# Gathering the gelus, pattern products and score pairs of an iteration between its two attentions

## The chip, the cores and the metric

The program runs on one core of a Trainium2 chip. Its time is the device time in microseconds (us) of one execution. Three runs of the kernel before gave 8908.90, 8930.07 and 8934.11 us, with a median of 8930.07 us. The core has a matrix engine (PE, with its weight loads as PEld), a vector engine (DVE), an activation engine (ACT), a general engine (POOL) and a queue that starts the DMAs (SP). Each works through its own list of instructions in order, and they wait for one another by semaphores.

## The reference

The input is 32 sequences of 512 tokens by 256 channels. Two layers follow each other, each with an attention and a second part, all with a residual sum and a layer norm ahead.

```python
x = x + L0_attn(layernorm(x))   # 16 heads of 16; q, k from a gelu of low-rank and rotary parts; causal softmax
x = x + L0_ffn(layernorm(x))    # sigmoid router, top 2 of 8 experts: 4 gated MLPs, identity, relu; plus a 4-tap causal conv
x = x + L1_attn(layernorm(x))   # 16 heads of 16, plain q, k, v; softmax over all 512 keys
x = x + L1_ffn(layernorm(x))    # below
# L1_ffn
acts   = gelu(einsum('bsd,nd->bsn', x, input_patterns)).mean(axis=1)   # 2048 patterns, mean over the tokens
...                                                                    # top-k, two small products, top-k
output = broadcast(out_per_seq, (B, S, d_model))                       # one row per sequence, added to all its tokens
```

So layer 0 needs a gelu for its projections, layer 1's second part needs a gelu over 2048 x 512 values for each sequence, and both attentions need an exponential. The router and the gated MLPs use a tanh.

## The kernel before, in words

The loop runs 34 turns. It is a pipeline over sequences: in one turn, layer 0's attention works on one sequence, layer 1's attention on another, and the norms, projections, experts and pattern products on sequences at other stages. A turn's work is a list of items, `ORDER`, made by `order()` (line 119), and every engine walks through the same list and does its own part of each item. So the order of the list is the order on each engine.

The frame of the list is 64 steps, numbered k = 0 to 63. Steps 0 to 31 are layer 0's attention and steps 32 to 63 are layer 1's. Each step has one item "t" (line 1078): for one pair of heads and one block of 128 keys, PE makes the transposed scores in a pair of PSUM banks, and ACT turns them into probabilities by an exponential (line 655). After two such steps one item "pv" (line 1009) multiplies the probabilities by the values. In layer 0 the scores are causal, so later key blocks are narrower and carry a mask product (lines 1064, 1082).

The exponential has to have the largest score of each row taken off. These maxima come from a second kind of score product, the item "s" (line 1060): PE makes the scores of one head pair and 128 queries against all keys, and DVE reduces them to a maximum (line 828). After eight "s" items an item "m" turns the maxima (PE line 1098, ACT line 671), and SP writes them as extra rows into `q_stack` (line 563), from where the "t" products of that group of heads take them. In the kernel before, each step has one "t" and one "s", the "s" being ten steps ahead (`LEAD = 10`).

"t" and "s" share four PSUM banks, two for each item, in the order of the list. A product may start when the item that last held its banks has been read:

```python
RING_BANKS = {"att": range(0, 4), "rest": range(4, 7)}
```

All other items share three banks. They stand in the two lists `REST` (line 100), one for each half of the turn, each with a weight, and `order()` spreads them over the 32 steps of that half by weight. The ones that the change touches are:

- "fills" 0 to 7: each is two blocks of 128 patterns (PE line 1032, weights `wf`), each followed by a gelu on ACT that also sums over the tokens (line 687).
- "c", "qc", "kc": layer 0's low-rank projections with a gelu (line 692). "low_c" splits the result on DVE into a high and a low part. "qr", "qs", "kr", "ks" are the rotary parts (DVE line 771 and after), "turned" their gelus (line 696), "split" the split of q and k on DVE (lines 918, 920) with a store to `qk_dram` by SP (line 523), "v 0" layer 0's values.
- "stats", "var", "xh", "turn": the steps of a layer norm and the transposes after it. "y" and "o" are an attention's output projection. "g", "u", "hid", "down", "router", "route", "conv", "relu", "simple" are layer 0's experts.
- "h" and "n": copying out the heads' sums (line 664) and dividing by the softmax's sum (DVE lines 840, 845).

"load" (lines 548, 555) is an item of SP: when the last "t" of one layer's half of the heads has been made, twelve DMAs write the q and k of the other layer into that half of `q_stack` and `k_stack`. The first "s" of those heads waits for them:

```python
if (pr, qt) == (0, 0):
    wait_for(pe, stacked[hf], b, 24 if hf == layer else 12)
```

An activation function needs its table in ACT. The exponential and the gelu are in different tables, so wherever ACT's list goes from one to the other an `ACT_TABLE_LOAD` stands in it. The tanh, copies and scaled copies bring no load.

After the loop come a short block for the last sequence and the selection of patterns (lines 1208 to 1572), which the change does not touch.

Of the kernel before, what the change touches and what calls it, by code (L numbers as in the profile page):

```python
# [79 lines left out]
LEAD = 10  # L80
# [6 lines left out]


def lead_of(k):

    s = (k + LEAD) % STEPS
    return ("s", s // 32, s % 32 // 16, s % 16 // 4, s % 4)


def group_of(G):
# [8 lines left out]
    + [(("v", 1, 0), 2), (("res",), 0), (("v", 1, 1), 2), (("var", 3), 3), (("xh", 3), 2), (("turn", 3), 3), (("x_load",), 0),  # L104
       (("xr_load",), 0), (("fills", 0), 4), (("stats", 0), 2), (("var", 0), 3), (("fills", 1), 4), (("xh", 0), 3),
       (("res_load",), 0), (("turn", 0), 4), (("bias", 0), 0), (("c",), 3), (("low_c",), 3), (("fills", 2), 3), (("qc",), 1),
# [3 lines left out]
     (("xh", 1), 3), (("turn", 1), 4), (("taps",), 0), (("logits",), 2), (("g", 0), 2), (("router",), 1), (("u", 0), 2),  # L110
     (("hid", 0), 2), (("fills", 3), 4), (("route",), 4), (("g", 1), 2), (("u", 1), 3), (("down", 0), 3), (("hid", 1), 2),
     (("fills", 4), 4), (("g", 2), 2), (("u", 2), 3), (("down", 1), 3), (("hid", 2), 2),
     (("fills", 5), 4), (("g", 3), 2), (("u", 3), 3), (("down", 2), 3), (("hid", 3), 2),
     (("fills", 6), 4), (("down", 3), 2), (("conv",), 2)]
    + [(("relu", t), 1) for t in range(TT)] + [(("fills", 7), 4), (("simple",), 2)],
)


def order():

    marks = {}
    for G in range(8):
        lay, hf, g = group_of(G)
        marks.setdefault((8 * G - 2) % STEPS, []).append(("m", lay, hf, g))
        marks.setdefault((8 * G + 9) % STEPS, []).append(("h", lay, hf, g))
        marks.setdefault((8 * G + 11) % STEPS, []).append(("n", lay, hf, g))
        if G % 2 == 0:

            marks.setdefault((8 * G + 16) % STEPS, []).append(("load", 1 - lay, hf))
    items = []  # L130
    for half, rest in enumerate(REST):
        total, said, left = sum(w for _, w in rest), 0.0, list(rest)
        for k in range(32 * half, 32 * half + 32):
            items += [step_of(k), lead_of(k)]
            if k % 2 == 0:
                u = (k // 2 - 1) % 32
                items.append(("pv", *group_of(u // TT), u % TT))
            items += marks.get(k, [])
            while left and said + left[0][1] / 2 <= total * (k % 32 + 1) / 32:
                said += left[0][1]  # L140
                items.append(left.pop(0)[0])
        items += [i for i, _ in left]
    return items
# [113 lines left out]
def build_layers(nc, top, sem, acts_sum, ident, x, wpack, wff, cpack, rpack, rope, out):  # L257

    with ExitStack() as ctx:
# [128 lines left out]
        stack_free = sem("stack_free")  # L388
# [129 lines left out]
        def _(sp):  # L518
            with sp.Fori(0, TURNS) as b:
# [6 lines left out]
                for here, (kind, *i) in enumerate(ORDER):  # L526
# [4 lines left out]
                    elif kind == "split":  # L531
                        hf, k = i
                        wait_for(sp, qk_lo_made, b, 2 * hf + k + 1)
                        if (hf, k) == (0, 0):

                            wait_for(sp, stacked[1], b, 12)
                        store_qk(0, hf, k)
                    elif kind == "load":
# [4 lines left out]
                        sp.sem_inc(stack_free, 1)  # L543
# [25 lines left out]
                    elif kind == "res":  # L569
                        wait_for(sp, biased, b, 1)  # L570
                        wait_for(sp, res_loaded, b, 0)
                        sp.dma_start(res_dram, xr[:, :, :]).then_inc(res_stored.sem, SEM_DMA)
                    elif kind == "x_load":
                        new = b % B
                        wait_for(sp, x_stored, b, 1)
# [997 lines left out]
```

## Time and profile before

| what | value |
|---|---|
| median of three runs | 8930.07 us |
| profiled execution: its own time | 8910.7 us |
| profiled execution: span | 8908.9 us |
| PE busy | 7302.5 us (82%) |
| DVE busy | 4927.3 us (55%) |
| ACT busy | 4300.2 us (48%) |
| POOL busy | 1116.2 us (13%) |
| mean granted TensorE clock | 0.827 |

[...] The lines of the profile group instructions by source line; a row's bracket gives the idle time of the engine just before it and what ended that.

### The profile page before, as it was taken

Reading aid. Unit: us, or ns where it says so; the run is one execution under the profiler, and the core shown is the slowest. Engines: PE = TensorE matmul, PEld = TensorE weight load, DVE = VectorE, ACT = ScalarE, POOL = GpSimd, SP = SyncE. Lnnn points to the kernel's source line nnn. Section 1 sums busy time; section 2 is a strip of 40 time slices with the busy share of each in tenths; the row PEclk is TensorE's granted clock in tenths of the full one; section 3 lists DMA queues with packets and bytes.
Section 4 is the critical chain, followed back from the end, with each engine's and each line's share of the span. In section 5 each row is a group of like instructions: output and inputs, shape, how many; then the busy total and the mean of one; then the engine's idle time right before and its main releaser. Section 6 shows DMA issues by size and latency. Waiting matters only on the chain. (4 is left out here: it accounts for less than half of the span.)

```text
span 8908.9 us, 117527 instructions
## 1 busy us (share of the span) xinstructions
PE 7302.5 (82%) x37009; PEld 3710.9 (42%) x37009; DVE 4927.3 (55%) x8724; ACT 4300.2 (48%) x6027; POOL 1116.2 (13%) x876
## 2 busy tenths in 40 slices
PE   7888888888888888888888888888888888888711
PEld 3444444444444444444444444444444444444300
DVE  5555555555555555555555555555555555555578
ACT  3555455554555545555544555455555545554400
POOL 2011111111110111111111011111111111011100
PEclk8888888888888888888888888888889888887855
DMA  3222222222222222222222222222222222222212
GB/s 89 61 58 46 61 57 46 50 55 59 60 54 61 53 51 58 54 46 56 53 61 59 55 60 45 61 58 49 46 60 54 61 60 54 60 54 50 80 58 94
DMA packets 288895, 513.65 MB, mean 58 GB/s; under 512 B 35856, under 2 KB 91664, under 8 KB 287632
## 3 DMA queue, kind: packets, MB, share of 16 engines
q1 hardware_dynamic: 288144, 504.43, 25.5%
q8 instruction: 375, 6.14, 0.3%
q14 instruction: 376, 3.08, 0.1%
HBM read 303.22 MB, written 196.61 MB: 56 GB/s over the span
## 5 line engine op out<-in xcount | busy, mean ns | idle before, releaser
L828 DVE TENSOR_REDUCE neg_max<-ring 128x2 f32<-128x1024 f32 (+3 forms) x2176 | 2220.7, 1021 | 2432.8 <-PE ring L1064 1579.0
L655 ACT ACTIVATE probs<-ring 128x1024 f32<-128x1024 f32 (+3 forms) x2176 | 1876.3, 862 | 1920.5 <-PE ring L1078 996.8
L1078 PE MATMUL ring<-q_stack,k_stack 50*128 50x512 f32 (+3 forms) x4352 | 1112.0, 507 | 888.8 <-ACT probs L655 691.8
L1009 PE MATMUL o_bank<-probs,values 128*32 128x512 f32 (+3 forms) x8712 | 1234.5, 645 | 2.9 <-PEq L1197 2.9
L1032 PE MATMUL ring<-xt,wf 128*128 128x512 f32 x2240 | 1184.0, 677 | 0.7 <-ACT xt L1240 0.7
L1060 PE MATMUL ring<-k_stack,q_stack 48*128 48x512 f32 (+3 forms) x4352 | 1032.5, 471 | 179.5 <-DVE neg_max L828 170.3
L1078 PEld LDWEIGHTS ring<-q_stack,k_stack 50*128 50x128 f32 x4352 | 452.4, 204 | 1742.3 <-ACT probs L655 896.0
L607 POOL TENSOR_TENSOR rstd<-var_eps,half_neg 128x4 f32<-128x4 f32 x136 | 138.1, 1016 | 4913.1 <-DVE var_eps L883 4913.1
L1032 PEld LDWEIGHTS ring<-xt,wf 128*128 128x128 f32 x2240 | 466.9, 220 | 684.3 <-issue 567.7
L687 ACT ACT_TABLE_LOAD x272 | 349.0, 1283 | 757.2 <-PE ring L1032 757.2
L993 PE MATMUL ring<-xt_hi,wh 128*128 128x512 f32 x1224 | 604.0, 493 | 39.6 <-ACT probs L655 39.6
L1060 PEld LDWEIGHTS ring<-k_stack,q_stack 48*128 48x128 f32 x4352 | 462.2, 209 | 414.8 <-DVE neg_max L828 277.4
L655 ACT ACT_TABLE_LOAD x442 | 567.1, 1283 | 54.6 <-PEq L492 39.4
L993 PE MATMUL ring<-xt_lo,wh 128*128 128x512 f32 x1224 | 545.1, 445 | 0.0
L993 PE MATMUL ring<-xt_hi,wl 128*128 128x512 f32 x1224 | 539.3, 441 | 0.0
L623 POOL TENSOR_TENSOR full<-full,cols 128x512 f32<-128x512 f32 (+3 forms) x340 | 355.5, 1046 | 26.7
L993 PEld LDWEIGHTS ring<-xt_hi,wh 128*128 128x128 f32 x1224 | 261.6, 214 | 221.8 <-ACT probs L655 110.4
L1082 PE MATMUL ring<-mask_k,identb 128*128 128x128 bf16 x2176 | 353.8, 252 | 0.0
L1064 PE MATMUL ring<-mask_q,identb 128*128 128x128 bf16 x2176 | 342.9, 245 | 0.0
L671 ACT ACTIVATE max_rows_sb<-ring 8x512 fp32r<-8x512 f32 x272 | 159.0, 584 | 364.6 <-PE ring L1098 364.6
L639 POOL TENSOR_TENSOR moe<-moe 128x1024 f32<-128x1024 f32 x34 | 79.7, 2345 | 2015.3 <-ACT moe L725 2015.3
L687 ACT ACTIVATE ring<-ring 128x512 f32<-128x512 f32 x544 | 318.5, 586 | 4.3 <-PE ring L1032 1.3
(195 smaller groups left out, 9419.3 us busy)
## 6 DMA issues: line engine op xcount, KB each, us to landing
qk_dram<-qk SPq DMA_DIRECT2D x272, 512.0 KB, 2.8
q_stack<-qk_dram SPq DMA_DIRECT2D x816, 128.0 KB, 4.8
k_stack<-qk_dram SPq DMA_DIRECT2D x816, 128.0 KB, 7.2
out<-x_in SPq DMA_DIRECT2D x35, 512.0 KB, 2.9
res_dram<-xr SPq DMA_DIRECT2D x34, 512.0 KB, 3.5
x_in<-in_x SPq DMA_DIRECT2D x34, 512.0 KB, 3.5
xr<-in_x SPq DMA_DIRECT2D x34, 512.0 KB, 5.3
x_in<-res_dram SPq DMA_DIRECT2D x34, 512.0 KB, 3.2
```

The costliest lines, as they stand in the source:

```text
L623: nc.gpsimd.tensor_tensor(out_, in0, in1, how).then_inc(conv_step.sem, 1)
L655: nc.scalar.activation(probs[:, u % 2, 2 * jp:2 * jp + 2, q0:S], pair(use)[:, :, q0:S], ACT.Exp, scale=SCALE).then_inc(freed(use), 1)
L671: nc.scalar.activation(max_rows_sb[:, :], bank(use)[0:8, :], ACT.Copy).then_inc(freed(use), 1)
L687: nc.scalar.activation(bank(use), bank(use), ACT.Gelu, accum_out=acts_sum[:, use[1], bass.ds(b, 1)]).then_inc(freed(use), 1)
L828: nc.vector.tensor_reduce(neg_max[:, hf, g, qt, :, at], pair(use)[:, :, 0:keys], AX.X, ALU.max, negate=True).then_inc(freed(use), 1)
L993: last = nc.tensor.matmul(dst, l, r, start=n == 0, stop=n == len(terms) - 1)
L1009: last = nc.tensor.matmul(o_bank[32 * j:32 * j + 32, q0:S], values[:, layer, kt, h * VW:h * VW + 32], probs[:, u % 2, j, q0:S], start=kt = ...
L1032: last = nc.tensor.matmul(dst, wf[:, cc, n * P:(n + 1) * P], xt3[:, cc, :], start=cc == 0, stop=cc == CC - 1)
L1060: last = nc.tensor.matmul(pair(use)[:, side, 0:keys], q_stack[r, hf, pr, qt * P:(qt + 1) * P], k_stack[r, hf, pr, 0:keys], start=True, sto ...
L1064: last = nc.tensor.matmul(pair(use)[:, side, qt * P:keys], identb[:, :], mask_q[:, :], start=False, stop=True)
L1078: last = nc.tensor.matmul(pair(use)[:, side, q0:S], k_stack[r, hf, pr, kt * P:(kt + 1) * P], q_stack[r, hf, pr, q0:S], start=True, stop=no ...
L1082: last = nc.tensor.matmul(pair(use)[:, side, q0:q0 + P], identb[:, :], mask_k[:, :], start=False, stop=True)
```

## The change

The list `ORDER` is made anew. `LEAD` is gone: the "s" items are taken from one stream, and a table says how many stand in each step. A third list, `BETWEEN`, stands after step 31, so that the list now has a stretch between the two attentions in which there is no "t".

```diff
-LEAD = 10
-def lead_of(k):
-    s = (k + LEAD) % STEPS
-    return ("s", s // 32, s % 32 // 16, s % 16 // 4, s % 4)
...
+BETWEEN = ("pv", "load", "c", "s", "s", "low_c", "f", "s", "h", "s", "qc", "kc", "s", "f", "n", "split00", "s", "split01", "s",
+           "qr", "f", "s", "qs", "s", "kr", "f", "s", "ks", "s", "f", "s", "turned0", "turned1", "s", "v0", "f", "s",
+           "split10", "split11", "s", "v1", "f", "s", "s", "f", "s", "s", "s", "s", "s")
+SCORES = {0: 1, **{k: 1 for k in range(5, 21)}, **{k: 1 for k in range(22, 32)}, **{k: 1 for k in range(52, 64)}, 56: 2, 59: 2, 62: 2}
+FIRST = TT * PAIRS - 1
...
+    stream = iter([s % STEPS for s in range(FIRST, FIRST + STEPS)])
+    owed = []
+    def score():
+        s = next(stream)
+        if s % 8 == 7:
+            owed.append(("m", *group_of(s // 8)))
+        return ("s", s // 32, s % 32 // 16, s % 16 // 4, s % 4)
...
-            items += [step_of(k), lead_of(k)]
+            items.append(step_of(k))
+            due = bool(owed)
+            for _ in range(SCORES.get(k, 0)):
+                items.append(score())
...
+            for what in BETWEEN:
+                due = bool(owed)
+                items.append(score() if what == "s" else ("fills", next(fills)) if what == "f" else named.get(what, (what,)))
+                if due:
+                    pay()
...
+                            sp.sem_inc(passed, 1)
                             wait_for(sp, stacked[1], b, 12)
```

The 64 "s" items of a turn now stand as follows: 27 in steps 0 to 31 (17 of layer 0 and 10 of layer 1), 22 in the stretch between (layer 1), none in steps 32 to 51, and 15 in steps 52 to 63 (layer 0). Before, each half had 32. All eight "fills", "c" to "ks", "turned", "split" and "v 0" stand in the stretch. In the lists of the rest, what is left keeps its sequence, spread over the 32 steps of its half: "v 1", "var 3", "xh 3" and "turn 3" come later in layer 0's half, "x_load" and "xr_load" with them. Five more semaphore increments of SP stand between two waits of one item; they count nothing that anything waits for.

The first place is ACT's list around the pattern products. In the kernel before, "fills 0" stands in step 16: line 655 is the exponential, 687 the gelu of a pattern block, 664 the copy of the heads.

```order
L655 ACTIVATE probs<-ring 128x1024
L468 REGISTER_ALU
L687 REGISTER_ALU
L687 ACT_TABLE_LOAD
L687 ACTIVATE ring,acts_sum<-ring 128x512
L468 REGISTER_ALU
L687 ISA
L687 ACTIVATE ring,acts_sum<-ring 128x512
L468 REGISTER_ALU
L655 ACT_TABLE_LOAD
L655 ACTIVATE probs<-ring 128x1024
```

In the changed kernel the same gelus (line 720) stand behind the gelu of "c" (line 725), and the exponential is line 688.

```order
L725 ACT_TABLE_LOAD
L725 ACTIVATE moe<-ring,cols 128x512
L497 REGISTER_ALU
L720 REGISTER_ALU
L720 ACTIVATE ring,acts_sum<-ring 128x512
L497 REGISTER_ALU
L720 ISA
L720 ACTIVATE ring,acts_sum<-ring 128x512
L478 REGISTER_ALU
L497 REGISTER_ALU
L697 ACTIVATE heads<-o_bank 128x512
L497 REGISTER_ALU
```

A load stood ahead of each block of gelus and behind it; now the next load is the one ahead of layer 1's first exponential. In a turn ACT's list had 25 loads and has 3.

The second place is PE's list in layer 1's attention. In the kernel before, at step 44: 1016 turns the heads ("n"), 1078 is "t", 1060 is "s", 1009 is "pv", 1032 a pattern block.

```order
L1016 MATMUL ring<-ident,heads 128x128 x4
L449 REGISTER_ALU
L1078 MATMUL ring<-q_stack,k_stack 128x512 x2
L449 REGISTER_ALU
L1060 MATMUL ring<-k_stack,q_stack 128x512 x2
L1009 MATMUL o_bank<-probs,values 32x512 x4
L449 REGISTER_ALU
L1032 MATMUL ring<-xt,wf 128x512 x2
L449 REGISTER_ALU
L1032 MATMUL ring<-xt,wf 128x512 x2
```

In the changed kernel, at steps 36 to 39, with "t" as line 1111 and "pv" as line 1042:

```order
L1111 MATMUL ring<-q_stack,k_stack 128x512 x2
L478 REGISTER_ALU
L1042 MATMUL o_bank<-probs,values 32x512 x4
L1111 MATMUL ring<-q_stack,k_stack 128x512 x2
L478 REGISTER_ALU
L1111 MATMUL ring<-q_stack,k_stack 128x512 x2
L478 REGISTER_ALU
L1042 MATMUL o_bank<-probs,values 32x512 x4
L1111 MATMUL ring<-q_stack,k_stack 128x512 x2
```

The "s" and the pattern blocks are gone from there, so that two "t" items that follow each other hold the two pairs of banks in turn.

The third place is the end of the stretch between on PE, in the changed kernel alone: 1065 is a pattern block, 1093 is "s", 1111 the first "t" of layer 1, 1131 an "m".

```order
L1065 MATMUL ring<-xt,wf 128x512 x2
L478 REGISTER_ALU
L1093 MATMUL ring<-k_stack,q_stack 128x512 x2
L478 REGISTER_ALU
L1093 MATMUL ring<-k_stack,q_stack 128x512 x2
L478 REGISTER_ALU
L1093 MATMUL ring<-k_stack,q_stack 128x512 x2
L478 REGISTER_ALU
L1093 MATMUL ring<-k_stack,q_stack 128x512 x2
L478 REGISTER_ALU
L1093 MATMUL ring<-k_stack,q_stack 128x512 x2
```

Five "s" items now stand one behind the other there, with nothing else between them, and layer 1's first "t" behind them.

## Rows read from the trace of the kernel before

**Rows 1.** Line 655 on ACT: count, duration ns min/median/max, first and last start
```profile
L655 ACT ACTIVATE probs<-ring x2176: 356/1023/1032, 40.8 to 8378.6; 128x1024 f32<-128x1024 f32 x124, 128x768 f32<-128x768 f32 x25, 128x256 f32<-128x256 f32 x25, 128x512 f32<-128x512 f32 x24
```
**Rows 2.** Stretches: start:end, length, busy by engine (instructions), granted clock, DMA share, GB/s
```profile
40.77:8381.00 8340.23, 7173.52 (x36656) 3651.73 (x36656) 4510.74 (x8364) 4277.09 (x5983) 1090.38 (x850) 0.84 0.26 55
3479.71:3496.01 16.30, 15.99 (x74) 6.50 (x74) 9.03 (x23) 5.95 (x8) 3.37 (x2) 0.51 0.52 72
3537.27:3602.31 65.04, 57.60 (x256) 27.17 (x256) 30.35 (x51) 35.83 (x50) 3.32 (x2) 0.79 0.26 63
3617.29:3725.58 108.29, 91.74 (x472) 45.22 (x474) 62.49 (x114) 61.54 (x87) 24.37 (x20) 0.92 0.15 26
```
**Rows 3.** Who waited for whom on PE: us in total, times, longest us
```profile
PE ring L1078 <- ACT probs L655: 691.8, 513, 2.7
PE ring L1060 <- DVE neg_max L828: 170.3, 201, 4.3
PE ring L1078 <- DMA q_stack<-max_rows_sb: 119.1, 70, 2.1
PE ring L1021 <- DVE merged L845: 94.5, 34, 2.8
```
**Rows 4.** ACT's table loads by line: count, busy us, mean ns, idle before and releaser
```profile
L655 ACT ACT_TABLE_LOAD x442 | 567.1, 1283 | 54.6 <-PEq L492 39.4 <-issue 7.0
L687 ACT ACT_TABLE_LOAD x272 | 349.0, 1283 | 757.2 <-PE ring L1032 757.2
L692 ACT ACT_TABLE_LOAD x102 | 130.9, 1283 | 1.8
L696 ACT ACT_TABLE_LOAD x34 | 43.6, 1283 | 0.6
```
**Rows 5.** ACT in time at a "fills" of layer 0's half: start, length, instruction
```profile
4033.43 1.28 ACT L687 ACT_TABLE_LOAD   x1 [3.60 <-PE ring L1032]
...
4036.03 1.28 ACT L655 ACT_TABLE_LOAD   x1
4037.32 1.02 ACT L655 ACTIVATE probs<-ring 128x1024 f32<-128x1024 f32 x1
```
**Rows 6.** PE in time at the same place
```profile
4029.65 5.40 PE L1032 MATMUL ring<-xt,wf 128*128 128x512 f32 x8
...
4038.40 0.44 PE L1078 MATMUL ring<-q_stack,k_stack 50*128 50x384 f32 x2 [2.06 <-ACT probs L655]
```
**Rows 7.** PE in time at a "fills" of layer 1's half
```profile
3671.37 0.50 PE L1078 MATMUL ring<-q_stack,k_stack 50*128 50x512 f32 x2 [0.88 <-ACT probs L655]
3672.00 0.51 PE L1060 MATMUL ring<-k_stack,q_stack 48*128 48x512 f32 x2
3672.43 1.07 PE L1009 MATMUL o_bank<-probs,values 128*32 128x512 f32 x8
3673.43 3.70 PE L1032 MATMUL ring<-xt,wf 128*128 128x512 f32 x8
3677.06 0.50 PE L1078 MATMUL ring<-q_stack,k_stack 50*128 50x512 f32 x2
3677.40 0.40 PE L1060 MATMUL ring<-k_stack,q_stack 48*128 48x512 f32 x2
...
3678.14 0.48 PE L993 MATMUL ring<-xt_hi,wh 128*128 128x512 f32 x1
...
3681.10 0.50 PE L1078 MATMUL ring<-q_stack,k_stack 50*128 50x512 f32 x2
```
**Rows 8.** The maximum of a full score pair on DVE
```profile
L828 DVE TENSOR_REDUCE neg_max<-ring 128x2 f32<-128x1024 f32 x1360 | 1659.0, 1220 | 1335.8 <-PE ring L1060 836.6 <-PE ring L1064 487.0
```
**Rows 9.** SP issuing one load of q and k, in time: start, length, instruction
```profile
3659.41 2.68 SPq L548 DMA_DIRECT2D q_stack<-qk_dram  x6
3662.13 2.78 SPq L555 DMA_DIRECT2D k_stack<-qk_dram  x6
```
**Rows 10.** DMA issues on the page: count, KB each, median us to landing
```profile
k_stack<-qk_dram SPq DMA_DIRECT2D x816, 128.0 KB, 7.2
```

More of the change, by code:

```diff
@@ L115 @@
-    + [(("relu", t), 1) for t in range(TT)] + [(("fills", 7), 4), (("simple",), 2)],
-)
-def order():
[L121 to L129, printed above, removed]
-    items = []
+    + [(("v", 1, 0), 2), (("res",), 0), (("v", 1, 1), 2), (("var", 3), 3), (("xh", 3), 3), (("turn", 3), 4), (("x_load",), 0),
+       (("xr_load",), 3), (("stats", 0), 2), (("var", 0), 3), (("bias", 0), 0), (("xh", 0), 3), (("res_load",), 0),
+       (("turn", 0), 2)],
@@ new lines @@
+    [(("y", 0, 0), 2), (("y", 0, 1), 3), (("o", 0, 0), 2), (("o", 0, 1), 2), (("var", 1), 3),
+     (("xh", 1), 3), (("turn", 1), 4), (("taps",), 0), (("logits",), 2), (("g", 0), 2), (("router",), 1), (("u", 0), 3),
+     (("hid", 0), 2), (("g", 1), 2), (("route",), 3), (("u", 1), 3), (("down", 0), 3), (("hid", 1), 2),
+     (("g", 2), 2), (("u", 2), 3), (("down", 1), 3), (("hid", 2), 2), (("g", 3), 2), (("u", 3), 3), (("down", 2), 3),
+     (("hid", 3), 3), (("down", 3), 2), (("conv",), 2)] + [(("relu", t), 1) for t in range(TT)] + [(("simple",), 2)],
+)
@@ L133, in order @@
         for k in range(32 * half, 32 * half + 32):
-            items += [step_of(k), lead_of(k)]
-            if k % 2 == 0:
+            items.append(step_of(k))
+            due = bool(owed)
+            for _ in range(SCORES.get(k, 0)):
+                items.append(score())
+            if k % 2 == 0 and k != 32:
                 u = (k // 2 - 1) % 32
                 items.append(("pv", *group_of(u // TT), u % TT))
[L138 to L141, printed above, removed]
-        items += [i for i, _ in left]
+            if k % 16 == 0 and k != 32:
+                items.append(("load", 1 - (k // 16 - 1) % 4 // 2, (k // 16 - 1) % 2))
+            if due:
+                pay()
+            if k != 33 and k % 8 == 1:
+                items.append(("h", *group_of((k // 8 - 1) % 8)))
+            if k != 35 and k % 8 == 3:
+                items.append(("n", *group_of((k // 8 - 1) % 8)))
+            said = rest_until(left, said, total, (k % 32 + 1) / 32)
+        items += [i for i, _ in left]
+        if half == 0:
+            fills = iter(range(FT // 2))
+            named = {"pv": ("pv", 0, 1, 1, TT - 1), "load": ("load", 1, 1), "h": ("h", 0, 1, 1), "n": ("n", 0, 1, 1),
+                     "v0": ("v", 0, 0), "v1": ("v", 0, 1), "turned0": ("turned", 0), "turned1": ("turned", 1),
+                     **{f"split{hf}{k}": ("split", hf, k) for hf in range(2) for k in range(2)}}
+            for what in BETWEEN:
+                due = bool(owed)
+                items.append(score() if what == "s" else ("fills", next(fills)) if what == "f" else named.get(what, (what,)))
+                if due:
+                    pay()
+    assert next(stream, None) is None and not owed
     return items
@@ L570, in _ @@
                         wait_for(sp, biased, b, 1)
+                        sp.sem_inc(passed, 1)
                         wait_for(sp, res_loaded, b, 0)
@@ L575, in _ @@
                         wait_for(sp, x_stored, b, 1)
+                        sp.sem_inc(passed, 1)
                         wait_for(sp, xh_made, b, 2 * TT)
```

21 lines of the change are left out of this document (11 added, 10 removed), and 3 rows, old and new, of the table REST.

## The prediction

> **What bounds the kernel now.** I read four views, in this order. The instructions of line 655 give the frame: the exponentials run from 40.8 to about 8381 us, so the 34 turns take 8340 us, 245.3 us each, and 528 us after them (the span is 8908.9) stay as they are [rows 1]. The stretches show what a turn is made of. PE is busy 7173.5 of these 8340 us, DVE 4510.7, ACT 4277.1, so PE is idle for only 34.3 us a turn, and no other engine is near its limit [rows 2]. [...] The list of waits then says where the 34.3 us are: 20.3 us a turn (691.8 over 34) are "t" products that wait for an exponential to free their banks, in 15 waits a turn; 5.0 us wait for a maximum on DVE, 3.5 us for the row maxima's DMA, 2.8 us for the merged heads ahead of "y" [rows 3]. Last, the table loads: 442 + 272 + 102 + 34 = 850, 25 a turn, of 1.283 us each [rows 4].
>
> Put together: PE is the engine that matters, it works through its list in order, and most of its idle time is ACT being late with an exponential.
>
> **The change part by part, for a turn.**
>
> Table loads. 25 become 3, so ACT saves 22 x 1.283 = 28.2 us. What PE sees of this is less. At a "fills" of layer 0's half the gelu's load starts when the first pattern block is ready, the exponential's load stands behind the second gelu, and its exponential starts at 4037.32 [rows 5]; PE's next "t" waits 2.06 us for it [rows 6]. At a "fills" of layer 1's half the same happens on ACT, but PE goes from the block to "t", "s" and on through twelve expert products without a wait [rows 7]. So the loads cost PE between 6 us (2.06 at the three "fills" of layer 0's half, nothing elsewhere) and 28.2 us (every load in the way). Of the 20.3 us, an ordinary hand-over is 0.88 us [rows 7]; with four of these a turn taken off, about 17 us are the loads'. I take -17, the value nearest the row of waits.
>
> Ordinary hand-overs. In layer 1's half no "s" stands in steps 32 to 51, so "t" products hold the two bank pairs in turn, and PE makes the next one while ACT still reads the last. That ends the 0.88 us waits there: -3, between 0 and -4.
>
> Restarts. Where PE has waited, the "t" after it takes 0.63 us to the next product (3671.37 to 3672.00), in a running stream 0.34 (3677.06 to 3677.40) [rows 7]. Some twenty waits a turn go, which is 20 x 0.29 = 5.8; I take -4, between 0 and -6, since new waits come.
>
> Row maxima and merged heads. "m" stood two steps ahead of its first "t"; now it stands three or more steps ahead, or has a part of the stretch behind it. Nearly all of the 3.5 us go: -3.4, between 0 and -3.5. "n 0 1 1" now stands in the stretch with most "fills" behind it, so "y 0" finds its heads merged: -2.8, at worst 0.
>
> Work that is only moved. Pairs, blocks and projections cost PE the same products wherever they stand. The stretch holds eight "fills" at 3.63 (from 3673.43 to 3677.06), 29 us; "c", four rotary products at 1.48 each (twelve products of 512 take 3678.14 to 3681.10, so six take 1.48), 7.4 us; 22 "s" at 0.34, 7.5 us; with the small ones about 48 us [rows 7]. DVE has 22 x 1.22 = 26.8 us of maxima in it [rows 8]; as long as its rope, splits and values take less than 21 us more, PE is the longer engine there. Only at its end, where five "s" stand bare, does DVE set the pace: 5 x (1.22 - 0.34) = 4.4 us, part of it under the start of layer 1: +3, at most 4.4 if it is this alone.
>
> Loads of q and k. This is the new wait. A load takes 5.5 us on SP to issue [rows 9], and the last DMA lands 7.2 us after [rows 10]: 12.7 us. Before, six steps, with a "fills" or the projections among them, lay between each load and the first "s" of its heads, and no row of waits names it. Now "load 0 0" stands at step 48 and its "s" at step 52. From the "t" that releases it to that "s", PE has five "t" at 0.34, two "pv" at 1.00 (3672.43 to 3673.43), "u 1", "down 0", "g 2" and "u 2" at 1.48 and a turn of heads, about 10 us [rows 7]. So PE waits some 3 us there, and behind it wait the next "t" and "pv", since PE's list is in order, and with them ACT. "load 0 1" (steps 0 to 5) is close to its cover, the other two are covered by the projections or by six steps of layer 0. I take +3, between 0 and +8.
>
> SP's list. The stores of "split", the loads and the "m" DMAs come in a new order, but each waits for work that its reader is steps behind; five more increments cost nothing that PE sees, and SP idles most of the turn: 0.
>
> Clock. In steps 0 to 5 the rows show PE busy for 15.99 of 16.30 us and yet a clock of 0.51; in layer 0's later steps, with three "fills" and the projections, 0.79; in layer 1's steps from 36 on, 0.92 [rows 2]. [...] A block that met the low level took 5.40 us instead of 3.63 [rows 6, 7]. All eight together should run at the upper level, worth about three times 1.8, -5. But layer 0's later steps lose their "fills" and projections. Their PE time is 57.6 us; less three blocks at 5.4 and the projections (8.9 us at the upper level, some 10 here) that leaves 31, and from 0.79 to 0.68 this grows by 5 us. I take 0, between -8 and +15.
>
> [...]
>
> Sum: -17 - 3 - 4 - 3.4 - 2.8 + 3 + 3 + 0 = -24.2 us a turn, 34 turns: -823 us. The profiled execution's own time is 8910.7 us (0.2% under the median of 8930.07), so 8088, and I say 8090 us. With the terms at half their spread the gain is between 15 and 33 us a turn: 7790 to 8400 us is this case's own range.
>
> **The rivals.**
>
> The stretch between is bound by hand-overs. PE and DVE alternate: an "s" needs a free bank pair, a projection needs DVE's split or rope before the next one, and each costs PE another 0.88 us wait. For 22 pairs that is 19 us, 16 more than I took, so a gain of 8 us a turn: 8640 us. For it: PE's waits for DVE are already 201 in number [rows 3], and DVE's maxima alone are 26.8 us of a stretch of 48, with its other items on top. Against: between most pairs stands a block of 3.6 us that waits for ACT alone.
>
> All of PE's idle time goes. If layer 1's half runs as PE can and q and k land in time, the 34.3 us of idle [rows 2] and some restarts go, less the 3 us at the end of the stretch: 37 us a turn, 7650 us. For it: ACT then has 28 us less to do. Against: "route", "hid" and the layer norms remain chains through three engines.
>
> Layer 1's attention loses its clock. This is the one that ends slower. Its steps from 36 on keep 91.7 us of PE time, less five "fills" (18.2) and 17 "s" (5.8), 67.7 us at 0.92 [rows 2, 7]. [...] At a clock c the same work takes 67.7 x 0.92 / c: at 0.68 it has eaten the 24 us, from there on the kernel is slower, and at 0.6 it takes 104 us, 36 more: 12 us a turn lost, 9320 us. For it: steps 0 to 5, at 0.51 with much the same mix. [...]
>
> That it does not do what it says is ruled out by the lists: three loads stand in ACT's list for a turn.
>
> **How the numbers follow.** My forecast has a chance of 0.56, the hand-overs 0.18, all idle gone 0.16, the lost clock 0.08, and 0.02 remain for gains and losses that cancel. A measurement here tells 0.3% (27 us) from no change; the first three cases are all faster than that: 0.90 faster, 0.02 within, 0.08 slower. The range that holds 8 in 10 reaches into both neighbours and leaves out the slow one: 7600 to 8650 us.
>
> **What would show it.** Right: 102 table loads; waits of "t" on the exponential down from 20 us to under 6 us a turn; no wait of "t" on the row maxima; a wait of "s" on `q_stack` or `k_stack` of some microseconds at step 52; a stretch without exponentials of about 50 us with a clock near 1.0 and PE busy nearly throughout; layer 1's half at 0.85 or more. Wrong: layer 1's half under 0.7 (the slow rival), a stretch of more than 60 us with PE waiting for DVE (the small gain), or waits for q and k above 8 us a turn.

## The result and the profile after

The changed kernel takes 8702.08 us (median of four, 8688.92 to 8715.25), the kernel before, on the same chip, 8919.49 us. The ratio is 0.9759, with a 95% interval of 0.9728 to 0.9791. It is faster, as forecast, but by 217 us and not by 823, and 8702 lies above the range of 7600 to 8650.

These are stretches of the changed kernel, with the columns of [rows 2] (the clock is the share of full speed that was granted): the whole loop from the first exponential to the end of the last, then one turn (the fifteenth) in pieces: steps 0 to 21, 22 to 30, the stretch between with step 31's end, and layer 1's steps 32 to 39, 40 to 47, 48 to 55, 56 to 63.

```profile
40.95:8159.04 8118.09, 7105.82 (x36648) 3613.77 (x36648) 4589.61 (x8364) 3324.66 (x5235) 1095.63 (x850) 0.84 0.27 57
...
3395.52:3451.11 55.59, 51.04 (x356) 27.83 (x354) 31.39 (x71) 23.58 (x37) 4.40 (x3) 0.93 0.48 95
3451.11:3477.97 26.86, 23.54 (x110) 9.73 (x110) 15.65 (x28) 8.15 (x15) 3.33 (x2) 0.56 0.20 61
3477.97:3545.70 67.73, 58.64 (x188) 29.02 (x188) 40.38 (x52) 19.81 (x45) 0.00 (x0) 0.88 0.27 63
3545.70:3561.74 16.04, 14.31 (x92) 7.99 (x92) 7.18 (x22) 10.61 (x13) 1.02 (x1) 0.86 0.01 2
3561.74:3584.55 22.81, 20.75 (x94) 9.98 (x90) 10.42 (x22) 10.96 (x15) 21.04 (x18) 0.78 0.04 11
3584.55:3604.14 19.59, 17.48 (x114) 9.67 (x112) 12.37 (x27) 10.60 (x13) 0.18 (x1) 1.00 0.53 70
3604.14:3629.48 25.34, 19.77 (x140) 10.70 (x138) 16.95 (x29) 14.02 (x22) 2.34 (x1) 0.98 0.10 22
```

A turn went from 245.3 to 238.8 us (8118.09 / 34). PE's idle time, the length less its busy time, fell from 34.3 us a turn [rows 2] to 29.8, and its busy time by 2.0. ACT's busy time fell by 28.0 us a turn (4277.09 to 3324.66), which the table loads explain:

```profile
L688 ACT ACT_TABLE_LOAD x68 | 87.2, 1283 | 103.7 <-issue 63.5 <-PEq L521 39.6
L725 ACT ACT_TABLE_LOAD x34 | 43.6, 1283 | 0.6
```

So 102 loads are left of 850 [rows 4], and the change does what it says. What stands in the place of the idle time that they caused is in PE's waits, to be laid beside [rows 3] (us in total, times, longest):

```profile
PE ring L1131 <- DVE max_parts L787: 262.2, 169, 3.1
PE ring L1093 <- DVE neg_max L861: 159.3, 279, 2.8
PE ring L1026 <- DVE moe L981: 122.5, 68, 4.4
PE ring L1111 <- ACT probs L688: 103.2, 213, 1.5
PE ring L1093 <- DMA k_stack<-qk_dram: 72.4, 46, 2.5
PE ring L1111 <- issue: 68.9, 29, 3.1
PE ring L1026 <- DVE xt_lo L934: 62.7, 68, 1.3
PE ring L1093 <- ACT probs L688: 59.5, 101, 0.9
...
PE o_bank L1042 <- ACT heads L697: 44.6, 37, 1.4
...
PE o_bank L1042 <- ACT probs L688: 30.2, 34, 0.9
```

"t" (line 1111) waits for exponentials 103.2 us where it waited 691.8, and its wait for the row maxima's DMA and "y"'s for the merged heads, 119.1 and 94.5 us before, are gone. The first row is new: "m" (line 1131) waits for DVE, 7.7 us a turn. So is the third: products of layer 0's experts, which stand in layer 1's half of the turn, wait 3.6 us a turn for a bank that DVE has not read.

Where "m" waits is seen in the stretch between, on PE (start, length, instruction, idle time before it):

```profile
3501.64 0.60 PE L1131 MATMUL ring<-ident,max_parts 128*8 128x128 f32 x4 [3.08 <-DVE max_parts L787]
...
3530.05 0.60 PE L1131 MATMUL ring<-ident,max_parts 128*8 128x128 f32 x4 [1.83 <-DVE max_parts L787]
```

and on DVE ahead of the first of these waits:

```profile
3498.80 0.42 DVE L951 CAST qk<-full 128x512 fp32r<-128x512 f32 x1
3499.25 0.69 DVE L953 TENSOR_TENSOR qk<-full,qk 128x512 fp32r<-128x512 f32 x1
3499.86 1.22 DVE L861 TENSOR_REDUCE neg_max<-ring 128x2 f32<-128x1024 f32 x1
3501.20 0.18 DVE L785 CAST max_parts<-neg_max 128x16 fp32r<-128x16 f32 x1
3501.41 0.18 DVE L787 TENSOR_TENSOR max_parts<-neg_max,max_parts 128x16 fp32r<-128x16 f32 x1
```

In the list "split00" stands ahead of an "s", and "m" behind it, with only "split01", which has no part on PE, between them. DVE works through the split (0.42 + 0.69), then this pair's maximum (1.22), then makes "m"'s operand. PE reaches "m" at once and stands there for 3.08 us, with the next pair, the rotary products and a pattern block behind it that need none of this. The stretch takes 67.7 us in place of the 50 forecast.

### The profile page after: what moved, and what is told of

Its sections match the earlier page's. It is cut to its first block and busy times, and to the rows that moved or that the text cites. A ratio compares the mean times of both kernels' runs of the same rounds, so it can differ in the third digit from the quotient of the medians.

```text
span 8689.8 us, 116949 instructions
## 1 busy us (share of the span) xinstructions
PE 7235.5 (83%) x37009; PEld 3672.5 (42%) x37009; DVE 5007.1 (58%) x8724; ACT 3347.8 (39%) x5279; POOL 1121.5 (13%) x876
## 3 DMA queue, kind: packets, MB, share of 16 engines
q14 instruction: 376, 3.08, 0.2%
## 5 line engine op out<-in xcount | busy, mean ns | idle before, releaser
L861 DVE TENSOR_REDUCE neg_max<-ring 128x2 f32<-128x1024 f32 (+3 forms) x2176 | 2195.9, 1021 | 1577.4 <-PE ring L1093 1060.5
L1111 PE MATMUL ring<-q_stack,k_stack 50*128 50x512 f32 (+3 forms) x4352 | 1126.8, 520 | 223.8 <-ACT probs L688 103.2
L1093 PE MATMUL ring<-k_stack,q_stack 48*128 48x512 f32 (+3 forms) x4352 | 1058.8, 496 | 294.3 <-DVE neg_max L861 159.3
L1042 PE MATMUL o_bank<-probs,values 128*32 128x512 f32 (+3 forms) x8712 | 1194.6, 627 | 77.8 <-ACT heads L697 44.6
L1065 PE MATMUL ring<-xt,wf 128*128 128x512 f32 x2240 | 1056.6, 616 | 0.7 <-ACT xt L1273 0.7
L1065 PEld LDWEIGHTS ring<-xt,wf 128*128 128x128 f32 x2240 | 430.6, 200 | 483.6 <-issue 469.0
L1131 PE MATMUL ring<-ident,max_parts 128*8 128x128 f32 x1088 | 211.2, 330 | 262.2 <-DVE max_parts L787 262.2
L873 DVE RECIPROCAL recips<-ring 128x16 f32<-128x16 f32 x272 | 69.1, 254 | 476.0 <-PE ring L1049 475.9
L1042 PEld LDWEIGHTS o_bank<-probs,values 128*32 128x32 f32 x8712 | 185.5, 117 | 325.7 <-issue 145.0
L1097 PE MATMUL ring<-mask_q,identb 128*128 128x128 bf16 x2176 | 319.2, 230 | 0.0
```

The costliest lines, as they stand in the source:

```text
L861: nc.vector.tensor_reduce(neg_max[:, hf, g, qt, :, at], pair(use)[:, :, 0:keys], AX.X, ALU.max, negate=True).then_inc(freed(use), 1)
L1042: last = nc.tensor.matmul(o_bank[32 * j:32 * j + 32, q0:S], values[:, layer, kt, h * VW:h * VW + 32], probs[:, u % 2, j, q0:S], start=kt = ...
L1065: last = nc.tensor.matmul(dst, wf[:, cc, n * P:(n + 1) * P], xt3[:, cc, :], start=cc == 0, stop=cc == CC - 1)
L1093: last = nc.tensor.matmul(pair(use)[:, side, 0:keys], q_stack[r, hf, pr, qt * P:(qt + 1) * P], k_stack[r, hf, pr, 0:keys], start=True, sto ...
L1097: last = nc.tensor.matmul(pair(use)[:, side, qt * P:keys], identb[:, :], mask_q[:, :], start=False, stop=True)
L1111: last = nc.tensor.matmul(pair(use)[:, side, q0:S], k_stack[r, hf, pr, kt * P:(kt + 1) * P], q_stack[r, hf, pr, q0:S], start=True, stop=no ...
```

## The experiments

The reading to test (theory A) is that the table loads were worth what the forecast said, and that the new order gives most of it back, through PE's waits for DVE at a few items and through the clock that TensorE loses with them. The rival (theory B): the loads never were worth 17 us a turn, or waits only move from item to item. (In the recorded texts TensorE is PE and VectorE is DVE.) Every kernel was timed against the kernel before on its own chip, where that took 8851 to 8919 us; the ratio is the measure. A turn is the loop's length over 34, from one traced execution of each kernel, so that turns of kernels from different chips can differ by up to 2 us for that alone (68 us over 34).

### e1_no_gelu_table and e5_after_no_gelu_table: the loads alone, and the order alone

The kernel before, and the changed kernel, with a tanh in the place of each gelu of the loop (they compute a tanh there), so that the loads for the gelus vanish and no item moves. One load a turn is left in both. The tanh of a pattern block takes 582 ns on the mean in e1, the gelu took 586 in the kernel before.

```diff
-nc.scalar.activation(bank(use), bank(use), ACT.Gelu,
+nc.scalar.activation(bank(use), bank(use), ACT.Tanh,
```

> The kernel before, in its own order, with a tanh in the place of every gelu of the loop (the results are those of a tanh): the tanh needs no other table than the exponential, so the 25 table loads a turn go and nothing moves. Theory A (the loads were worth what PE's waits for the exponential said, and the changed order gives most of it back in new waits): 15 to 22 us a turn less, 8170 to 8410 us, well under the changed kernel's 8702. Rival B (the loads were largely covered, and their going is worth about what the change gained): 4 to 8 us a turn, 8650 to 8780 us.

> The changed kernel's order, with a tanh in the place of every gelu of the loop, so that its three or so table loads per turn vanish as well (it computes a tanh instead of the gelu). Beside the kernel before with the same edit (8365 us, 228.4 us a turn) it shows the order alone. Theory A, the gathered order loses TensorE's clock in the attention that it thins out and adds waits of m and of layer 1's experts on VectorE: 235 to 238 us a turn, 8580 to 8690 us, with the half-clock steps 22 to 31 still at a granted clock near .6, so the order by itself costs 200 to 320 us and the loads alone had carried the gain. Theory B, the order is neutral or good by itself and what is missing went to the loads' remainder: no slower than 8400 us.

Measured: e1 8365.45 us, ratio 0.9441 (0.9374 to 0.9508); e5 8715.82 us, 0.9827 (0.9784 to 0.9870). The loop and the leading waits of e1:

```profile
41.81:7803.34 7761.53, 6782.79 (x36652) 3488.39 (x36656) 4482.63 (x8364) 3211.94 (x5167) 1090.79 (x850) 0.89 0.28 59
```
```profile
PE ring L1060 <- DVE neg_max L828: 374.5, 337, 5.9
...
PE ring L1078 <- ACT probs L655: 286.1, 397, 1.9
```

and of e5:

```profile
40.64:8176.71 8136.07, 7117.85 (x36648) 3634.89 (x36648) 4598.04 (x8363) 3235.95 (x5167) 1095.62 (x850) 0.84 0.27 56
```

In the order before, the loads are worth 245.3 - 228.3 = 17.0 us a turn between the two traces, and 15.0 by the medians on e1's chip (8874.78 us for the kernel before): the low end of theory A's 15 to 22, and near the forecast's -17. But only 5.5 of the 17.0 is PE's idle time: the waits for exponentials fall by 11.9 us and those for maxima rise by 6.0. The other 11.5 us are PE's busy time, at a clock of 0.89 in place of 0.84 with the same products. In the new order taking two of the last three loads out as well brings nothing (239.3 us a turn). So the change has all that the loads had to give, and its order by itself costs 239.3 - 228.3 = 11.0 us a turn (10.1 by the two ratios). Of the 11.0, PE's idle time is only 1.2: the waits that the order brings are little more than those it takes away. The other 9.9 are busy time, 7117.85 us against 6782.79 with the same products, at a clock of 0.84 in place of 0.89. Theory B's first form falls; e5 came 26 us above theory A's range, with its steps 22 to 30 at 0.56 as theory A had it.

### e4_fills_alone: gelus, products and projections gathered, the score pairs left one per step

```diff
-SCORES = {0: 1, **{k: 1 for k in range(5, 21)}, ...}
-FIRST = TT * PAIRS - 1
+SCORES = {k: 1 for k in range(64)}
+FIRST = 10
```

with the "s" taken out of `BETWEEN`.

> One part of the change alone: all gelus, pattern products and layer 0's projections in the stretch between, but the score maxima one in each step as before (ten steps ahead), none in the stretch. Theory A: the stretch takes 45 to 52 us instead of 68, since no m and no bare s stand in it, and layer 1's half 95 to 105 instead of 86, since its t and s share the banks again: 8450 to 8700 us in all, with PE's wait of m for DVE under 2 us a turn. Rival B (what counts is that the loads go, the maxima's place does not matter): 8690 to 8720 us.

Measured: 8814.57 us, ratio 0.9936 (0.9908 to 0.9965), a miss for both. The loop and the longest wait:

```profile
40.95:8274.47 8233.52, 7153.64 (x36648) 3643.91 (x36648) 4470.77 (x8363) 3319.77 (x5235) 1089.34 (x850) 0.82 0.27 56
```
```profile
PE ring L1093 <- DVE neg_max L861: 446.2, 461, 5.2
```

With as few loads as the changed kernel, it saves 0.6%, 1.7 us a turn. Theory A's parts came: in the fifteenth turn the stretch takes 47.2 us, layer 1's half 97.2, and "m" waits for DVE 0.4 us in the whole loop. The time did not, since steps 0 to 21, which theory A left out, take 68.6 us there in place of 55.6. Beside e1, which has the pattern blocks spread over the attentions, a turn is 13.9 us longer: 3.0 of it idle time (the wait above is 374.5 in e1), 10.9 busy time, at 0.82 in place of 0.89. So the blocks had been work that PE did while DVE reduced a pair, and most of what their going cost shows as clock. Moving the pairs, the rest of the change, then brought the other 1.8%.

### e2_m_later, e3_bank_route, e11_experts, e12_spread: one part of the order at a time

All four are the changed kernel with items moved. e2: "m" a pattern block or a "t" later, so that DVE has time for its operand.

```diff
+    later(("m", 1, 0, 1), ("fills", 2))
+    later(("m", 1, 1, 0), ("fills", 6))
+    later(("m", 1, 1, 1), ("t", 1, 0, 0, 0, 1))
+    later(("m", 0, 0, 1), ("t", 0, 0, 0, 1, 0))
```

e3 and e11 both put the heads' turn "n" behind "u 0"; e3 puts "route" ahead of "hid 0", e11 behind "u 1". The edit of e11:

```diff
-     (("hid", 0), 2), (("g", 1), 2), (("route",), 3), (("u", 1), 3), (("down", 0), 3), ...
+     (("hid", 0), 2), (("g", 1), 2), (("u", 1), 3), (("route",), 3), (("down", 0), 3), ...
...
+    items.remove(("n", 1, 0, 0))
+    items.insert(items.index(("u", 0)) + 1, ("n", 1, 0, 0))
```

e12 spreads the stretch's pairs in twos and threes behind pattern blocks, with two bare ones at its end:

```diff
-           "split10", "split11", "s", "v1", "f", "s", "s", "f", "s", "s", "s", "s", "s")
+           "split10", "split11", "s", "v1", "s", "f", "s", "s", "s", "f", "s", "s")
```

> The changed kernel with four of the eight m items (the turned maxima) moved behind the next pattern products or the next step, so that PE does not stand at an m right behind the last s of its group. Theory A: PE's wait of its m transposes for DVE, 262 us in all (7.7 us a turn), falls below 2 us a turn and the turn gets 4 to 8 us shorter: 8430 to 8570 us. Rival C (DVE sets the pace of the stretch, and a wait that leaves m comes back at the next s): 8670 to 8710 us, with the wait of s for DVE up by as much.

> The changed kernel with u 0 ahead of the n that stood before it in layer 1's attention, so that u 0 does not get the bank that g 0 still holds, and with the router's choice (route) ahead of hid 0. Theory A: the wait of PE's products for DVE's gates at steps 43 and 48, 3.5 us a turn, falls by 2 to 3 us, and the turn by 2 to 4: 8565 to 8635 us. Rival C (waits move to the next product): 8680 to 8710 us.

> The changed kernel (8702 us) with the order of layer 1's experts alone put right: the second expert's u ahead of the route, and n behind the first u. Theory A (TensorE's waits for a bank behind VectorE's long pieces are the new cost of the order, and each can be taken away by itself): the 3.5 us a turn of waits on VectorE's moe go, half clock in the steps 43 to 50 falls with them, together 4 to 7 us a turn, 8460 to 8570 us. Theory B (the waits move on): 8620 to 8710 us.

> The changed kernel with the stretch alone in another order: the score pairs in twos and threes behind the pattern products, two bare ones at its end in place of five; the m products stand where the change puts them, behind the score pair that completes their group's next. Theory A (in the stretch the m products' wait for VectorE's row maxima and the bare pairs are the cost): the stretch falls from 68 to 62 to 65 us, 8560 to 8650 us, and some of the m waits of 4.9 us stay, since a pair right ahead of an m still gives VectorE a 1.2 us reduction first. Theory B (the number of row maxima in the stretch sets its length, whatever their order): 67 to 69 us, 8680 to 8730 us.

| kernel | us | ratio (95%) | us a turn |
|---|---|---|---|
| changed | 8702.08 | 0.9759 (0.9728 to 0.9791) | 238.8 |
| e2, "m" later | 8557.88 | 0.9635 (0.9565 to 0.9705) | 235.1 |
| e3, "n" and "route" early | 8617.03 | 0.9705 (0.9636 to 0.9774) | 237.6 |
| e11, "n" and "route" later | 8530.86 | 0.9644 (0.9609 to 0.9680) | 233.4 |
| e12, pairs spread | 8629.99 | 0.9719 (0.9673 to 0.9766) | 238.0 |

PE's waits in e2 and e3:

```profile
PE ring L1103 <- DVE neg_max L871: 237.5, 301, 5.3
PE ring L1036 <- DVE moe L991: 174.8, 68, 4.4
...
PE ring L1141 <- DVE values L809: 43.1, 34, 1.3
PE ring L1141 <- DVE max_parts L797: 35.5, 41, 1.3
...
PE ring L1141 <- DVE full L814: 28.4, 34, 0.8
```
```profile
PE ring L1035 <- DVE qk L1000: 195.2, 34, 6.2
```

In e2 "m" waits 1.0 us a turn for its operand and 2.1 for banks that DVE holds (`values`, `full`), 3.1 in place of 7.7; nearly as much comes back at the maxima (+2.3) and at the experts (+1.5), so both of its theories are half right. e3 takes the experts' wait and makes a new one of 5.7 us, since the first expert's split ("hid 0") then stands behind the route; e11 has neither row, and its gain is 3 us a turn by the ratio, 5.4 between the traces. In e12 "m" waits 8.5 us a turn in place of 7.7. Its time lies in theory A's range, on a chip where the kernel before takes 8851 us, but its stretch in theory B's (68.3 us in the fifteenth turn): spreading the pairs alone gives the stretch nothing. The intervals of e3 and e12 overlap the changed kernel's, those of e2 and e11 do not.

### e7_reordered and e9_route_tail: the parts together

e7 has e2's moves, "n" behind "u 0", and the pairs in twos. e9 is e7 with "route" behind "u 1", and the stretch as in e12, so that e9 is e2, e11 and e12 together.

> The changed kernel with three moves: the m products of layer 1 and one of layer 0 later, behind fills or a t (as in the run e2_m_later); n behind the first product that needs no bank of it; and in the stretch the score pairs spread in twos behind the pattern blocks, with three bare ones at its end in place of five. Theory A (new waits on VectorE are a large part of what is missing): the stretch falls from 68 to 57 to 60 us, the m and expert waits from 11 us a turn to under 3, and the time to 8400 to 8530 us. Theory B (waits only move, since the clock and VectorE's row maxima bind): 8540 to 8640 us, with the wait of s on the row maxima up by as much as the others fall.

> The run e7_reordered (8377 us, 230.3 us a turn) with two more moves: the route, ten us of small VectorE work, behind the second expert's u in place of ahead of it (step 48, where down's product waits 5.4 us a turn for a bank that VectorE frees only after the route), and two bare score pairs at the stretch's end in place of three. Theory A (the waits on VectorE are real time of TensorE): the wait in step 48 goes to under 1 us and 4 to 6 us of the turn with it, 8180 to 8260 us. Theory B (VectorE has that work to do in any case, and the next product of the experts waits for it): the wait moves to down 1 or to the next g, and the time stays at 8330 to 8400 us.

Measured: e7 8377.36 us, ratio 0.9438 (0.9398 to 0.9477); e9 8195.73 us, 0.9195 (0.9180 to 0.9211). e7 is a little under theory A's range, with the stretch at 58.7 us as expected, and e9 within its own. In e7 one large wait is left that theory A had expected to go; its row in the list, its place on PE, and what DVE does there (the route begins at line 836; 992 and 998 read the second expert's banks):

```profile
PE ring L1037 <- DVE moe L992: 182.3, 34, 5.7
```
```profile
3441.38 0.58 PE L1037 MATMUL ring<-wh,qk 128*128 128x256 f32 x1 [5.32 <-DVE moe L992]
```
```profile
3430.54 1.01 DVE L836 TENSOR_SCALAR r_score<-r_tanh 128x32 f32<-128x32 f32 x1
...
3440.64 0.69 DVE L992 SCALAR_TENSOR_TENSOR moe<-moe,ring 128x512 f32<-128x512 f32 x1
```

The route holds DVE for 10 us, and the bank that "down 0" needs is read behind it. In e9 the bank is read first, and that row is gone. Its loop and its largest waits on DVE:

```profile
41.79:7674.20 7632.41, 6810.51 (x36648) 3505.71 (x36648) 4572.49 (x8364) 3291.25 (x5235) 1096.26 (x850) 0.88 0.29 60
```
```profile
PE ring L1104 <- DVE neg_max L872: 173.0, 262, 5.3
...
PE ring L1142 <- DVE max_parts L798: 33.0, 39, 1.3
```

"m" waits 1.0 us a turn for its operand now. e9 takes 5.6 us a turn off e7's 230.1 (224.5); the wait it removed was 5.4. Of the 5.6, 2.1 are idle time (the wait for `k_stack`, 46.3 us in all before, is 84.2) and 3.5 busy time. Against the changed kernel e9 saves 14.3 us a turn, though e2, e11 and e12 by themselves save 1.2, 1.2 and 0.4 points of the ratio, together 2.8, and e9 5.6. One wait taken away alone brought others on PE's list, in e2 2.3 us a turn more at the maxima, in e3 a new one of 5.7 behind the route; with the large ones away together, in e9, the clock is higher too, 0.88 for 0.84, and PE's busy time falls by 8.7 us of the 14.3. Of e9's two moves the tail was not run by itself. e9 is the fastest kernel of this study.

### e6_pads and e10_two_early: the clock in steps 22 to 30

In the changed kernel these steps run at 0.56; in the kernel before, steps 16 to 32 ran at 0.79 [rows 2]. e6 adds two products of constants ahead of each of ten pairs there, which the pair overwrites. e10 is e9 with two of the stretch's pattern products moved behind step 25's "t", and its pairs closed up.

```diff
+                        if layer == 1 and hf == 0 and 4 * pr + qt < 10:
+                            for side in range(2):
+                                nc.tensor.matmul(pair(use)[:, side, :], wh[:, 0:P], wh[:, 0:S], start=True, stop=True)
```
```diff
+    at = items.index(step_of(25)) + 1
+    items[at:at] = [("fills", 0), ("fills", 1)]
```

> The changed kernel with twenty more products a turn: ahead of each of the ten score pairs of layer 1 that stand in the steps 22 to 31, two 128x512 products of constant operands into the banks that the pair then overwrites. It is 20 x .22 = 4.4 us more work a turn at full clock, 8.8 at half. Theory A (those steps run at half clock since TensorE has too little to do in them): the granted clock of steps 22 to 31 rises from about .6 to over .85, and the 8.2 us that half clock adds there fall by 5 or more, so the turn gets no longer in spite of the added work: 8600 to 8720 us. Theory B (the clock there has nothing to do with how full TensorE is): the clock stays and the turn grows by 4 to 9 us: 8840 to 9000 us.

> The run e9_route_tail with two of the stretch's eight pattern products taken out of it and put behind the t of step 25, in the steps whose granted clock is .5 to .6; it brings one more pair of table loads a turn. It fills those steps with work that is needed in any case, where e6_pads filled them with products that nobody uses. Theory A (the clock there follows TensorE's work, and half clock costs time): clock of steps 25 to 30 over .8, the half-clock excess of 7 us there under 4, the turn 1 to 5 us shorter than e9's in spite of the loads. Theory B (these steps are paced by hand-overs between the engines, so a higher clock only lengthens the waits, as in e6_pads, where the steps took 28.4 us in place of 26.3): clock up, and the turn 0 to 4 us longer than e9's.

Measured: e6 8831.66 us, ratio 0.9943 (0.9919 to 0.9967); e10 8484.56 us, 0.9518 (0.9503 to 0.9534). These steps in e6, then these steps and the stretch in e9 and in e10:

```profile
3507.82:3535.84 28.02, 23.67 (x128) 11.02 (x128) 15.05 (x27) 8.06 (x15) 3.33 (x2) 0.82 0.18 57
```
```profile
3254.97:3281.67 26.70, 23.52 (x110) 9.73 (x110) 15.65 (x28) 8.15 (x15) 3.32 (x2) 0.56 0.21 61
3281.67:3341.91 60.24, 55.82 (x189) 27.79 (x190) 39.80 (x52) 19.69 (x45) 0.00 (x0) 0.91 0.30 71
```
```profile
3354.11:3381.02 26.91, 22.35 (x126) 9.75 (x126) 16.09 (x28) 13.27 (x24) 3.33 (x2) 0.95 0.14 42
3381.02:3444.54 63.52, 53.03 (x173) 26.64 (x174) 40.17 (x52) 17.04 (x37) 0.00 (x0) 0.84 0.30 68
```

With more work for TensorE the clock there is 0.82 and 0.95 in place of 0.56. In e10's turn shown it had not fallen yet when the added products began; in a turn in which it had, behind a wait of 2.14 us for `k_stack`, it came back with them. The rows are ahead of the products, and behind them:

```profile
4753.50:4760.00 6.50, 6.33 (x34) 3.33 (x32) 3.16 (x3) 2.49 (x4) 0.00 (x0) 0.51 0.54 161
...
4769.00:4781.00 12.00, 8.56 (x61) 3.44 (x60) 10.45 (x19) 5.66 (x9) 3.33 (x2) 1.00 0.01 2
```

e10's steps take two pattern products, 7.3 us, in the same 27 us, which is an estimate of what the low clock cost there. Yet both kernels are slower than their own base. e6's turn is 4.2 us longer than the changed kernel's, about what twenty products take (an estimate: 4.9 us, from twelve in 2.96 [rows 7]): theory A's clock, nearly, and theory B's time. In e10 the clock fell elsewhere, in the stretch (0.84 for 0.91) and in steps 0 to 21 (0.79 for 0.87 in the turns shown), and over the whole loop it is 0.89 for 0.88. The stretch, with two blocks less, takes 3.3 us more, because those blocks covered the maxima:

```profile
PE ring L1106 <- DVE neg_max L874: 435.1, 424, 4.5
```

That wait is 7.7 us a turn longer than e9's 173.0, and e10's turn 8.5 us longer (233.0), with PE's busy time up by 0.8. So the clock of one place could be raised, but that did not shorten the turn; the longer wait for DVE decided it. Neither theory of e10 had named the stretch as the place.

## Why the prediction was right or wrong

Each term of the sum beside what the two lists of waits show, in us a turn:

| step | forecast | measured |
|---|---|---|
| loads and hand-overs: "t" waits for exponentials | -20 | -17.3 (691.8 to 103.2) |
| row maxima's DMA | -3.4 | -3.5 |
| merged heads | -2.8 | -2.8 |
| end of the stretch, and all waits of "s" for maxima | +3 | -0.3 (170.3 to 159.3) |
| loads of q and k | +3 | +2.1 (72.4) |
| restarts and clock: PE's busy time | -4 and 0 | -2.0 |
| "m" waits for DVE's `max_parts` | not in the sum | +7.7 |
| experts wait for DVE's `moe` | not in the sum | +3.6 |
| other new rows: "issue", `xt_lo`, heads, "s" and "pv" for exponentials | not in the sum | +7.8 |

Two small waits of the kernel before, 2.1 us a turn together, went as well. With rows under 12 us left out the terms come to -6.8; the loop is 6.5 us shorter. The -2.0 of busy time holds two opposite parts: -11.5 that the loads had cost (e1) and +9.9 that the order costs (e5 beside e1).

**Right.** What was to go went, within 3 us of 26. The loads' -17 is near what e1 measured (15.0 to 17.0), but that is in part luck: it was read off a list of waits, and in e1 two thirds of it were clock and not wait. Of the signs named for it these came: 102 loads, "t" waiting 3.0 us a turn for exponentials, no wait of "t" on the row maxima, layer 1's half over 0.85 on the mean. The wait for `k_stack` came in size and not in place: it stands mostly at the first "s" of step 22, where a pair waits up to 2.5 us and which the forecast had held to be covered, and less at step 52. The stretch of about 50 us with a clock near 1.0 did not come; what came is a sign that the forecast had named as wrong, a stretch of more than 60 us with PE waiting for DVE.

**Wrong: "Work that is only moved", and with it "Clock".** These are the steps that failed: the first held that moved work costs PE the same wherever it stands, the second put the clock at 0. The first compared totals: 48 us of PE against 26.8 us of maxima and less than 21 us of other DVE work, "PE is the longer engine there". In the turn shown DVE is busy for 40.4 of 67.7 us, so that comparison held, and still PE waits 9.1 us there (67.73 - 58.64), and its busy time is 58.6 us and not 48, in part at half clock. PE takes its list in order and waits where an item stands right behind the one that feeds it (3.08 and 1.83 us at "m"), however much time both engines have in all. Every "m" was put behind the item that follows its eighth "s" in the list. In the stretch that item is twice a "split", which has no part on PE, so that on PE "m" stands right behind the pair whose maximum it needs. The row maxima's step looked only at what comes behind "m" (its DMA and the "t"), not at what "m" itself waits for.

The same step left out what the moved work had covered. In layer 1's half a pattern block stood ahead of the route and another ahead of "g 2"; with these and the pairs in PE's list, DVE was through its 10 us of routing before PE needed the bank, and the list of waits that [rows 3] is from has no row for an expert's bank. The change took blocks and pairs out and left the chain. The wait that it uncovered, at "down 0", is 2.1 us a turn on the mean in the changed kernel, and 5.4 in e7, where the waits ahead of it are gone. The other 1.5 of the 3.6 us is at "u 0", and is a matter of banks: spread anew, the list has "n" ahead of "u 0", so that "u 0" gets, of three banks, the one that "g 0" still holds. (What was left of the lists did not quite keep its sequence, either: "route" now stands behind "g 1", and "bias 0" ahead of "xh 0". "g" has no part on DVE, so DVE's own order there is the same.)

The clock was weighed as what the pattern blocks gain and layer 0's later steps lose, 0 in all; the order cost 9.9 us a turn of busy time. The -5 and the +5 in that 0 were the author's estimate: no run shows that the pattern blocks are what keeps the clock up, only that it was 0.82 and 0.95 in steps 22 to 30 with products added (e6, e10). The eight blocks did not all run at the upper level: the stretch is at 0.88. By the turns shown, steps 22 to 30 are the largest part of what the order cost: 0.56 in the changed kernel's turn and in e5's, 0.94 in e1's. In the changed kernel the clock falls there behind the new wait for `k_stack`, and stays low into the stretch:

```profile
3453.22 0.50 PE L1093 MATMUL ring<-k_stack,q_stack 48*128 48x512 f32 x2 [2.25 <-DMA k_stack<-qk_dram]
```
```profile
3448.00:3454.40 6.40, 3.36 (x32) 1.40 (x24) 3.62 (x9) 1.45 (x3) 1.02 (x1) 1.00 0.85 154
3454.40:3488.70 34.30, 31.63 (x131) 14.53 (x131) 19.91 (x33) 11.23 (x17) 3.33 (x2) 0.50 0.35 77
```

In 29 of the 34 turns that wait is over 1 us, and the clock of the 24 us from there on is 0.51 on the mean; in the other five turns it is 0.68. So the wait is not the only cause, and no run takes it away by itself. "Loads of q and k" had its length nearly right and nothing of what follows it.

**The rivals.** In time the first one came nearest (8640): the stretch bound by hand-overs between PE and DVE, 16 us longer than forecast; it is 18 longer than 50. But its mechanism, a wait at each of 22 pairs, is not what the rows show: a few items wait 1 to 3 us each, and the rest of the excess is slower products. (The 201 waits for DVE that spoke for it are those of 34 turns, six a turn.) The lost clock of layer 1's attention did not come: 0.78 to 1.00 there, over 0.9 on the mean. No run here tests why. Where the clock did fall was layer 0's steps 22 to 30 (0.56), which the forecast had put at about 0.68 and at 5 us. All idle gone did not come either.

**The size of the miss.** e9, with the same gathering and the same 102 loads, has 20.8 us a turn off the kernel before, where the forecast was 24.2 for the changed one, and takes 8196 us. So the forecast described an order in which the new waits are absent, and some 500 of the missing 610 us were in the places of a few items and in the clock that rose when they were moved. What remains open is how far e9's higher clock is a result of the shorter waits, which the runs show together and not apart.

## What to carry to other kernels

When work is taken out of a place, list what it covered there, on every engine, and price each chain that it uncovers; when it is put somewhere else, walk the in-order list and ask of each item how long before it its producer stands, since two busy totals that fit beside each other say nothing about that. After a large reordering the list of waits by line names the few items to move, but remove the waits together before judging: in e2 and e3, one at a time, part or all of them moved to the next item. And read the granted clock behind each new wait, since the list of waits has only the wait itself.

## What was not expected of the hardware

After a wait of 3.08 us TensorE's granted clock fell from 1.00 to 0.50 for the next 3.4 us, and products of 0.50 us took 0.79. The two stretches are up to the end of that wait and behind it:

```profile
3488.70:3502.40 13.70, 10.62 (x39) 5.02 (x37) 8.54 (x15) 4.65 (x12) 0.00 (x0) 1.00 0.38 76
3502.40:3505.80 3.40, 3.40 (x9) 2.47 (x8) 1.64 (x3) 0.56 (x1) 0.00 (x0) 0.50 0.42 161
```

So slower products followed this wait, on top of its length, which fits e1 and e9, where PE's busy time fell by 11.5 and 8.7 us a turn with the same products. And PE, busy for 31.63 of 34.30 us behind the wait of 2.25 us for `k_stack`, was at 0.50 all that time; in e10, with two pattern products put there, it went from 0.51 to 1.00.
